# Feed-forward of a windowed transformer: GELUs ahead of the next rows' normalisation, Newton steps moved, extra groups dropped

**Profiler page.** How to read it: one execution, slowest core, us unless ns; L and a number is a source line. 1 busy time by engine, 2 the same in 40 slices (tenths; PEclk the granted TensorE clock), 3 DMA queues, 4 the chain that set the end, 5 groups by cost and what they waited for, 6 DMA issues and landing times. The chain is left out here.

```text
span 5798.4 us, 146909 instructions
## 1 busy us (share of the span) xinstructions
PE 5025.7 (87%) x41260; PEld 4183.0 (72%) x41260; DVE 4110.3 (71%) x11388; ACT 3810.7 (66%) x12357; POOL 2461.0 (42%) x3763
## 2 busy tenths in 40 slices
PE   5987877998279997999979998899978999799994
PEld 3665776997268885788758887688867888578873
DVE  4554575777658885788768887688867888578876
ACT  1112333343169995899859997699967999489982
POOL 0000000000356662666636665466635666266660
PEclk7887897999689998999989999899999999899997
DMA  0000210000111111111101111111111111111110
GB/s 20 0 0 15 45 28 1 0 0 0 40 26 24 24 27 45 24 24 24 48 24 25 24 24 47 25 24 24 24 44 28 24 24 25 48 24 24 24 48 26
DMA packets 103070, 144.76 MB, mean 25 GB/s; under 512 B 65245, under 2 KB 72690, under 8 KB 102386
## 3 DMA queue, kind: packets, MB, share of 16 engines
q1 hardware_dynamic: 93410, 107.27, 8.2%
q0 software_dynamic: 9232, 33.12, 1.8%
HBM read 49.13 MB, written 2.10 MB: 9 GB/s over the span
## 5 line engine op out<-in xcount | busy, mean ns | idle before, releaser
L1900 ACT ACTIVATE d_probs<-d_S_ps,d_neg_max 128x96 f32<-128x96 f32 x3072 | 1003.0, 342 | 58.3 <-issue 47.2
L1503 POOL TENSOR_TENSOR d_qk<-d_qk,d_sin_terms 128x512 f32<-128x512 f32 x768 | 960.9, 1273 | 30.6 <-DVE d_sin_terms L2078 30.6
L1677 PEld LDWEIGHTS d_S_ps<-d_kT,d_q_blocks 128*128 128x128 f32 x6144 | 795.1, 193 | 2.5
L1677 PE MATMUL d_S_ps<-d_kT,d_q_blocks 128*128 128x96 f32 x6144 | 793.8, 272 | 0.0
L2078 DVE TENSOR_TENSOR d_qk<-d_A_ps,d_tables 128x512 f32<-128x512 f32 x768 | 527.5, 687 | 230.2 <-ACT d_squares L1856 163.0
L1900 ACT ACTIVATION_READ_ACCUMULATOR d_probs<-d_S_ps,d_neg_max 128x1 f32 x3072 | 638.4, 208 | 0.0
L1634 PE MATMUL d_A_ps<-d_wqkv_hi,d_xT_hi 128*128 128x512 f32 x1152 | 560.2, 486 | 14.9 <-DVE d_sin_terms L2078 10.2
L1856 ACT ACTIVATE d_squares<-d_A_ps 128x512 f32<-128x512 f32 x768 | 462.4, 602 | 131.2 <-PE d_A_ps L1636 131.0
L2078 DVE TENSOR_TENSOR d_sin_terms<-d_A_ps,d_tables 128x512 f32<-128x512 f32 x768 | 522.5, 680 | 0.0
L1908 ACT ACTIVATE d_probsT<-d_PT_ps 96x512 f32<-96x512 f32 (+1 forms) x768 | 460.3, 599 | 80.5 <-PE d_PT_ps L1687 80.0
L1641 PE MATMUL d_T_ps<-d_ident,d_qk 128*128 128x128 f32 x3072 | 485.0, 281 | 31.9 <-POOL d_qk L1540 27.8
(11 more groups left out here) (406 smaller groups left out, 11091.4 us busy)
## 6 DMA issues: line engine op xcount, KB each, us to landing
d_v_early<-d_v SPq DMA_DIRECT2D x192, 256.0 KB, 2.9
d_v_early<-d_v SPq DMA_DIRECT2D x192, 128.0 KB, 2.3
d_tables<-L_ffn_rotary POOLq DMA_DIRECT2D x7, 2048.0 KB, 8.4
d_qk<-L_ffn_Wqkv POOLq DMA_DIRECT2D x21, 512.0 KB, 4.0
d_xs<-d_xb SPq DMA_DIRECT2D x56, 127.0 KB
d_xs<-d_xb SPq DMA_DIRECT2D x96, 63.5 KB
ax_fp_blocks<-L_ffn_blocks_gu SPq DMA_DIRECT2D x16, 256.0 KB, 3.9
ax_fp_scales<-L_ffn_scales_gu SPq DMA_DIRECT2D x64, 64.0 KB, 3.4
```

What stands on the lines that cost most here:

```text
L1503: nc.gpsimd.tensor_tensor(c4[:, :, s, :], c4[:, :, s, :], s4[:, :, 1 - s, :], ALU.add).then_inc(rotated, 1)
L1677: last = nc.tensor.matmul(S[g % 2][:, n * SEEN:(n + 1) * SEEN], qx[:, p, half, :], kT[b][jj][:, p, HALF * half:HALF * half + SEEN], start= ...
L1900: nc.scalar.activation(pr[:, g, n, seen_columns(g)], S[g % 2][:, n * SEEN:(n + 1) * SEEN], ACT.Exp, bias=nmax[:, g, n:n + 1], accum_out=de ...
```

**Old kernel.**

- time, median of 3 runs: 5807.92 us (5799.93 to 5813.72)
- the profiled execution, its own time: 5800.15 us
- its span in the trace: 5798.4 us
- PE busy: 5025.7 us (87%)
- DVE busy: 4110.3 us (71%)
- ACT busy: 3810.7 us (66%)
- POOL busy: 2461.0 us (42%)
- one feed-forward (4973 to 5049 us): PE, DVE, ACT busy: 61.20, 45.83, 37.57 of 76 us, mean granted clock 0.89
- the start of the next layer (5049 to 5100 us): PE busy: 32.98 of 51 us, mean granted clock 0.67
- the rest of its attention (5100 to 5650 us): PE, ACT busy: 534.40, 499.05 of 550 us, mean granted clock 0.99

**Reference program.**

```python
def attn_layer(x, Wqkv, qs, ksc, Wo):
    q, k, v = jnp.split(x @ Wqkv, 3, -1)          # 16 heads of 64
    q = l2norm(q) * qs
    k = l2norm(k) * ksc
    q = q * cos * scale + rotate_half(q) * sin * scale
    k = k * cos * inv + rotate_half(k) * sin * inv
    out = local_attention(q, k, v)                # windows of 32, each sees itself and the one before
    return out @ Wo

def ffn_layer(x, g, bln, W1, b1, W2, b2):
    mu = x.mean(-1, keepdims=True)
    var = ((x - mu) ** 2).mean(-1, keepdims=True)
    xn = (x - mu) / jnp.sqrt(var + 1e-05) * g + bln
    a, gate = jnp.split(xn @ W1 + b1, 2, -1)      # 341 hidden units each
    return a * jax.nn.gelu(gate, approximate=False) @ W2 + b2
```

**Modification.** ScalarE applies the first two GELUs of a group, then normalises the next group's rows, then applies the third GELU, makes the guess for the group two ahead, and splits the transposed rows. VectorE takes the statistics of the group two ahead before the third chunk's product, makes the first Newton step after that product, splits off the low part, and then makes the other two steps. The last two groups of a layer no longer prepare groups that don't exist, and the counts of the semaphores follow. At the start of a layer GpSimd rotates the second tile's keys before it works on their norms, ScalarE makes the guess for those norms one operation earlier, and the split of the feed-forward's first weight moves from there to the end of the attention's tiles.

```diff
@@ sync engine @@
-                    with sp.Fori(0, GROUPS) as g:
+                    last_group = GROUPS - 1
+                    def shift_group(g):
                         sp.wait_ge(resid_f, (l * GROUPS + g) * 2 + 6)
+                        sp.sem_inc(waits_met)
                         sp.wait_ge(shift_main, DMA * (l * SHIFTS + (GROUPS + J) + g))
                         sp.sem_inc(waits_met)
                         shift(g * 2, 2, shift_main)
-                        sp.wait_ge(f_xn, (l * (GROUPS + 1) + g) * 4 + 8)
+                        if g is not last_group:
+                            sp.wait_ge(f_xn, (l * GROUPS + g) * 4 + 8)
+                            sp.sem_inc(waits_met)
                         sp.wait_ge(shift_row, DMA * (l * SHIFTS + (GROUPS + J) + g))
                         sp.sem_inc(waits_met)
                         shift_rows(g * 2, 2)
+                    with sp.Fori(0, GROUPS - 1) as g:
+                        shift_group(g)
+                    shift_group(last_group)
@@ GpSimd @@
                     rotate(l, 0, 0)
                     scale_q(f0, 0)
+                    rotate(l, 1, 1)
                     floor_k(l, 1)
                     newton_k(l * XS + 1, 1)
-                    split_w1(l)
...
                         if lead:
-                            rotate(l, u + 1, 1)
                             scale_k(f1, l * XS + (u + 1), 1 - b)
...
                         if lead == 2:
                             floor_k(l, u + 2)
                             newton_k(l * XS + (u + 2), b)
+                            rotate(l, u + 2, 1)
                     tiles_of_layer(pool, tile)
+                    split_w1(l)
@@ TensorE @@
-                    def hidden_units(g, gp):
+                    def hidden_units(g, gp, more=True):
...
-                        transpose_group(mg + 1)
+                        if more:
+                            transpose_group(mg + 1)
...
-                    hidden_units(GROUPS - 1, 1)
+                    hidden_units(GROUPS - 1, 1, more=False)
                     outputs(GROUPS - 2, 0)
                     outputs(GROUPS - 1, 1)
@@ ScalarE @@
                     drain_q_T(f0, 1)
+                    guess_k(l * XS + 1)
                     square(l, 1, 3)
-                    guess_k(l * XS + 1)
...
-                    def group(g, gp):
+                    def gelu(q, c):
+                        sz = FF_CHUNKS[c][1]
+                        act.wait_ge(f_gate_ps, q * 3 + (c + 1))
+                        if c == 0:
+                            act.wait_ge(f_act, q * 3 + 3)
+                        if c == 2:
+                            act.wait_ge(f_act, q * 3 + 4)
+                        nc.scalar.activation(gl[0:sz, c % 2, :], S[c % 2][0:sz, :], ACT.Gelu,
+                                             bias=vecs[0:sz, 5 + c:6 + c]).then_inc(f_gelu, 1)
+                    def group(g, gp, more=2):
                         q = l * GROUPS + g
-                        act.wait_ge(f_xT_ps, m0 + (g + 1))
-                        group_normalise(g + 1, s0 + (g + 1), 1 - gp)
-                        for c, (o, sz) in enumerate(FF_CHUNKS):
...
-                        split_group(m0 + (g + 1))
-                        group_guess(s0 + (g + 2))
-                    with act.Fori(0, GROUPS // 2) as i2:
+                        gelu(q, 0)
+                        gelu(q, 1)
+                        if more:
+                            act.wait_ge(f_xT_ps, m0 + (g + 1))
+                            group_normalise(g + 1, s0 + (g + 1), 1 - gp)
+                        gelu(q, 2)
+                        if more == 2:
+                            group_guess(s0 + (g + 2))
+                        if more:
+                            split_group(m0 + (g + 1))
+                    with act.Fori(0, GROUPS // 2 - 1) as i2:
                         for gp in range(2):
                             group(i2 * 2 + gp, gp)
+                    group(GROUPS - 2, 0, more=1)
+                    group(GROUPS - 1, 1, more=0)
@@ VectorE @@
-                    def group(g, gp, residual=True):
+                    def group(g, gp, residual=True, more=2):
                         q = l * GROUPS + g
+                        s2 = s0 + (g + 2)
                         gate(q, gp, 0)
                         if residual:
                             for half in range(2):
                                 add_outputs(g - 2, gp, half)
                         gate(q, gp, 1)
+                        if more == 2:
+                            group_stats(g + 2, s2)
+                            group_variance(s2, gp)
                         gate(q, gp, 2)
-                        group_stats(g + 2, s0 + (g + 2))
-                        split_group_low(m0 + (g + 1))
-                        group_variance(s0 + (g + 2), gp)
-                        group_rstd(s0 + (g + 2), gp)
+                        if more == 2:
+                            group_rstd(s2, gp, steps=(0,))
+                        if more:
+                            split_group_low(m0 + (g + 1))
+                        if more == 2:
+                            group_rstd(s2, gp, steps=(1, 2))
...
-                    with v.Fori(1, GROUPS // 2) as i2:
+                    with v.Fori(1, GROUPS // 2 - 1) as i2:
                         for gp in range(2):
                             group(i2 * 2 + gp, gp)
+                    group(GROUPS - 2, 0, more=1)
+                    group(GROUPS - 1, 1, more=0)
```

More of the change, by code:

```diff
@@ L1739, in transpose_group @@
                         last.then_inc(f_xT_ps, 1)
-                    m0 = l * (GROUPS + 1)
+                    m0 = l * GROUPS
                     def tile(j, jj, b, lead=2, pair=None):
@@ L1842, in _ @@
                     pe.wait_ge(resid_f, (l + 1) * (GROUPS * 2) + 4)
-                    pe.wait_ge(f_newton, (l + 1) * ((GROUPS + 2) * F_STEPS))
+                    pe.wait_ge(f_newton, (l + 1) * (GROUPS * F_STEPS))
             @block.scalar
@@ L1938, in _ @@
                     drain_q_T(f0, 1)
+                    guess_k(l * XS + 1)
                     square(l, 1, 3)
-                    guess_k(l * XS + 1)
                     exps(l, 0, 0)
-                    m0 = l * (GROUPS + 1)
-                    s0 = l * (GROUPS + 2)
+                    m0 = l * GROUPS
+                    s0 = l * GROUPS
                     def group_guess(ms):
@@ L2033, in _ @@
                     nc.scalar.activation(table_probe[:], fx[0:1, 0:1], ACT.Gelu).then_inc(probed, 1)
-                    def group(g, gp):
-                        q = l * GROUPS + g
-                        act.wait_ge(f_xT_ps, m0 + (g + 1))
-                        group_normalise(g + 1, s0 + (g + 1), 1 - gp)
-                        for c, (o, sz) in enumerate(FF_CHUNKS):
[L2040 to L2047, removed]
-                        split_group(m0 + (g + 1))
-                        group_guess(s0 + (g + 2))
-                    with act.Fori(0, GROUPS // 2) as i2:
+                    def gelu(q, c):
[8 more added lines that the diff above has]
+                    def group(g, gp, more=2):
+                        q = l * GROUPS + g
+                        gelu(q, 0)
[9 more added lines that the diff above has]
+                    with act.Fori(0, GROUPS // 2 - 1) as i2:
                         for gp in range(2):
                             group(i2 * 2 + gp, gp)
+                    group(GROUPS - 2, 0, more=1)
+                    group(GROUPS - 1, 1, more=0)
             @block.vector
@@ L2170, in group_variance, with group_rstd @@
                             nc.vector.tensor_scalar(dst, fmv[:, gp, :, 1], LN_EPS, None, ALU.add).then_inc(f_ve, 1)
-                    def group_rstd(ms, gp):
-                        v.wait_ge(f_guess, ms + 1)
-                        for i in range(3):
+                    def group_rstd(ms, gp, steps=range(3)):
+                        for i in steps:
                             var, step, root = (fve_ps, fst_ps, frt[:]) if i == 0 else (fve[:], frt2[:], frt_ps)
@@ L2178, in group_rstd @@
                             else:
+                                v.wait_ge(f_guess, ms + 1)
                                 v.wait_ge(f_ve, ms * 2 + 2)
@@ L2185, in group_rstd @@
                                                            ).then_inc(f_newton, 1)
+                        if 2 not in steps:
+                            return
                         v.wait_ge(f_newton, ms * F_STEPS + F_STEPS)
```

**After the run.** The edit saved 2.4% of the run time.

| | before | changed |
|---|---|---|
| time, median | 5803.93 us (4 runs, 5799.59 to 5813.72) | 5665.93 us (4 runs, 5663.15 to 5677.24) |
| ratio to before, 95% interval | | 0.9763 (0.9749 to 0.9778) |
| profiled execution's span | 5798.4 us | 5664.7 us |
| one layer, mean of five | 690.0 us | 664.1 us |
| its feed-forward (GELU's table load to the next one) | 92.0 us | 70.3 us |

What follows compares the result with a forecast made beforehand. No feed-forward engine was full; TensorE idled behind ScalarE's normalisation, held by VectorE's Newton chain. Gains of 12, 4 and about 5 us, 21 us a layer, make 126 us in six, less 6 us for the shifts: 5688 us, range 5660 to 5730 us.

Steps and rivals of the forecast that it cites:

- the queue of the shifts: Shift transfers after the last residual: already lagging 12.2 us, would lag more and may hold the next layer's first tile; 6 us off.
- three gains: Per layer: 12 us from shorter feed-forward groups, 4 us from the last group, about 5 us at the layer's start.
- What bounded the feed-forward: Feed-forward group: TensorE idles 2.29 us because ScalarE, held 2.30 us by VectorE's Newton chain, normalises before the first GELU.
- The length of a group: Feed-forward: a group falls from 9.97 us to about 8.3 us, 1.7 us less; 12 us a layer over seven steps.
- The last group: Feed-forward's end: without transposes and statistics of groups that don't exist, 15.3 us falls to about 11 us, 4 us less.
- The layer's start: Layer's start: TensorE idles 7.39 us for GpSimd's rotation, scaling and row copy; about 5 us less expected.
- The weight split at its new place: End of the attention's tiles: claimed to cost nothing, since GpSimd waits for TensorE there.
- My strongest argument for a slower kernel: Attention: fewer TensorE gaps bring clock 0.94 instead of 0.99, costing 28 us a layer, about 5850 us; slower given 0.02.

**Why the prediction was right, and where its parts were off.**

The forecast was 5688 us (5660 to 5730), with 126 us gained and 6 us lost again to the queue of the shifts. Measured were 5665.93 us, 138.0 us less than the 5803.93 us of before: inside the range, and 22 us below the forecast. The mechanism was right, and each of its three gains came; what was off was the size of one, a gain that it had no term for, and the place of the loss.

The main cause is the place of the GELUs. The kernel before with nothing but the first two GELUs ahead of the normalisation took 5712.39 us (5806.75 us for before beside it), 17.1 of the 25.8 us that a layer gained. Against that kernel the changed one has a last group that is 1.6 us shorter (12.18 to 10.57 us) and a layer's start that is 7.1 us shorter, which makes the 25.8 us complete.

By its terms, in the mean of five layers, the prediction had 12 us for the groups, where 14.3 us came; 4 us for the last group, where 4.5 us came; 5 us for the next layer's start, where 5.0 us came; and no term for the 1.9 us by which the stretch behind that start is shorter.

**What bounded the feed-forward: right, and the main cause.** The prediction said that TensorE stood still because ScalarE, itself held by VectorE's Newton chain, normalised the next rows before it applied the first GELU. With the GELUs moved alone, TensorE's 2.29 us of idle time before the third chunk and ScalarE's 2.30 us before the normalisation are gone in the middle groups, as in the changed kernel. ScalarE's instructions start in the order of its program, and what waits at the head holds back what is ready behind it. In the timeline of a group of before, the first gate bank was complete at 5684.1 us, and its GELU started behind the normalisation at 5687.8 us, with TensorE waiting for that GELU:

```profile
5683.73 0.40 PE L1815 MATMUL d_S_ps<-d_ff_xT_lo,d_w_hi 128*128 128x512 f32 x1
...
5687.79 1.24 ACT L2046 ACTIVATE d_squares<-d_S_ps,d_vectors 128x512 f32<-128x512 f32 x2
```

The Trainium skill ("PSUM — Partial Sum Buffer", Engine vs sequencer instructions) says that the queues of ScalarE, VectorE and GpSimd are strictly first in, first out. The trace agrees.

**The Newton steps: moved too, and worth nothing on top.** The prediction gave their move no price of its own. With the GELUs ahead and the Newton steps and ScalarE's guess put back, the kernel took 5673.64 us and a layer 664.1 us, as long as with them moved. The wait for them goes with the GELUs' move: ScalarE waited 18.1 us for VectorE's result in a feed-forward of before and 2.1 us once the GELUs were ahead, since two GELUs pass before it asks. Moving the GELUs and moving the Newton steps relieve the same wait. With the GELUs put back in the changed kernel (5707.61 us), a layer is only 8.0 us longer, and still 17.9 us shorter than before. Of these 17.9 us, 4.5 us are the last group and 6.5 us the next layer's start; 6.7 us lie between the first group and the last and are left for the Newton steps and the guess. That is by elimination, as no run moved them alone in the kernel before.

**The length of a group: right in the middle, too small at the first.** I put a group at 8.3 us and took 1.7 us off each of seven steps, 12 us a layer. The middle ones take 8.11 to 8.22 us, which is close. But the first step, from the first group to the second, fell from between 14.1 and 16.3 us to between 10.6 and 11.6 us, and some middle groups of before took 10.6 us and not 9.97 us. The window table of the kernel before has two stretches of the same length, one with such a longer group:

```profile
4999.00:5009.00 10.00, 8.70 (x46) 7.26 (x45) 5.75 (x26) 4.64 (x10) 0.00 (x0) 0.85 0.06 13
5009.00:5019.00 10.00, 7.72 (x48) 6.10 (x47) 6.37 (x27) 5.21 (x11) 0.00 (x0) 1.00 0.06 13
```

TensorE is busy 8.70 us for 46 matmuls at a clock of 0.85, and 7.72 us for 48 at 1.00. The fall of the clock came behind TensorE's idle time before the third chunk (2.28 us, ahead of the matmul at 4997.19 us). The same table of the changed kernel has 1.00 in three stretches on end, from 4890 to 4920 us. The prediction took one pair of groups at 9.97 us for all of them. From the first matmul of the first group to that of the last it was 74.1 us and is 59.0 us in this layer, 15.1 us less; in the mean of five layers it is 14.3 us less, and not 12 us.

**The last group: right, but its price is not the groups' alone.** I forecast 4 us less from the groups that don't exist; it is 4.75 us (15.32 to 10.57 us), and 4.5 us in the mean of five layers. With those groups dropped and the GELUs put back behind the normalisation the last group takes 10.57 us as well, so dropping them is enough. But with the GELUs moved alone it takes 12.18 us, and with the extra groups prepared again in the changed kernel 11.44 us. Each of the two changes takes a normalisation out of the GELUs' way, so on top of the moved GELUs the dropped groups bring only 0.9 to 1.6 us here.

**The layer's start: right, and more behind it.** I forecast about 5 us less where TensorE was idle for 7.39 us. Its idle time fell to 1.81 us, and the way from the layer's first transpose to the end of that wait shortened by 5.14 us, in the mean of five layers by 5.0 us. What the rotation, the guess and the weight split bring each was not tried. The weight split at its new place shows no cost: the feed-forward's first matmul starts 4.1 us after GELU's table load in the mean, before and now.

Missed was the clock behind the wait: the next stretch of 168 matmuls takes 17.4 us at a clock of 1.00, and took 19.7 us at 0.87 (19.3 us in the mean). With the layer's start alone put back, the kernel took 5706.04 us, the wait is 7.36 us again, and the stretch takes 19.3 us at 0.89. The short wait is not all of it, though: in four other kernels with the same start and a wait of 1.8 us, the stretch took 17.4 us in 12 of 20 layers and 18.8 to 19.0 us in 8. In the stretch of before, eight matmuls of 96 columns take 1.86 us at 5091.35 us and 1.03 us at 5099.18 us:

```profile
5091.35 1.86 PE L1677 MATMUL d_S_ps<-d_kT,d_q_blocks 128*128 128x96 f32 x8
...
5099.18 1.03 PE L1677 MATMUL d_S_ps<-d_kT,d_q_blocks 128*128 128x96 f32 x8
```

The Trainium skill ("TensorE: Matmul & The Clock Gate", What's actually happening) says that the array's clock is halved, to 1.2 GHz, unless it has been busy of late. The trace agrees: the 0.87 is the mean of a part at one half and a part at 1.00, the level of 2.4 GHz.

My strongest argument for a slower kernel was that fewer gaps would bring a lower clock in the attention, at 0.94. The runs show nothing of the kind: from 4980 to 5520 us of the changed kernel TensorE is busy for 527.28 of 540 us at a clock of 1.00, and over the whole execution the mean clock is 0.925, before 0.921.

The gain at the start holds for five layers and not six. In the first layer TensorE waits for the early values, whose transfers stand in the sync engine's queue behind the shifts (in the changed kernel the last row transfer starts at 1638.52 us, takes 6.51 us, and the first transfer of the early values starts at 1645.52 us). The waits of that stretch, kernel before:

```profile
PE d_O_ps L1701 <- DMA d_v_early<-d_v: 28.7, 1, 28.7
```

and changed kernel:

```profile
PE d_O_ps L1712 <- DMA d_v_early<-d_v: 35.5, 1, 35.5
```

What the start won, this wait took: the first layer's attention went from 632.9 to 632.2 us.

**The queue of the shifts: the loss is there, at another place.** I took off 6 us because its lag might hold the next layer's first tile. Inside the layers nothing that costs time waits for it: with the last group's two transfers left out, the kernel took 5668.16 us, and a layer takes 663.9 us and not 664.1 us. So the step that failed is that the lag holds the next layer's first tile. But the program's last block starts 2.6 us after the last row transfer. The queue needs about 9.5 us a group, which groups of 10 us hid and groups of 8.1 us don't, and the last shift starts 19.6 us after the last residual (12.2 us before). VectorE's idle time before the last block grew from 21.69 to 29.03 us, so 7.3 us are given back there.

In sum, in the profiled executions: 129.2 us from five layers, where the forecast had 105 us; 0.7 us from the first one's attention and 11.4 us from the last feed-forward and the last block, where it had 15 us with the loss taken off; less 7.5 us by which the stretch ahead of the first layer, whose code is the same, happened to be longer. That makes the 133.7 us between the two spans to within 0.1 us. So the forecast was 24.2 us too low for the five layers and 2.9 us too high for the rest.

**What to carry to other kernels.**

On an engine that works in order, look for the instruction that waits at the head while a later one's input lies ready, and move that one ahead: two moved statements brought 94 us here, and a reordering of the producer on top brought nothing more. When a profile has two waits in one chain, the price of both fixes is not the sum. And when a loop gets shorter, compare its new length with what each queue beside it needs for a round (8.1 us against 9.5 us here); the surplus is paid where something waits for that queue to be empty.

**What the runs showed of the hardware.**

- A row transfer of the shifts (four pieces of 64 numbers out of one partition) occupies the sync engine's queue for 5.6 to 6.5 us in the changed kernel's feed-forwards, while the transfer of the other 127 partitions takes 0.8 us of it. With the gaps between them, a group's two transfers take 9.2 to 9.9 us of the queue's time, while a middle group takes 8.11 to 8.22 us.
- Pauses of TensorE can cost twice. The pause of 7.4 us at the layer's start was followed by a clock of 0.87 and 2.3 us more for the same matmuls, and in all 15 layers of the three kernels that have it the stretch behind it took 18.7 to 19.7 us. A pause of 1.8 us there was followed by 17.4 us in 17 of 25 layers and by 18.8 to 19.0 us in 8. Pauses of 2.3 us in each group were followed by a clock of 0.85 in some groups and 1.00 in others. With pauses of 0.24 us it stayed at 1.00.
- The same code ahead of the change reached the same load between 540.55 and 558.49 us in eight executions. Differences below 10 us between kernels are better read from periods inside the trace than from the whole times.
